# Row statistics by a square root on ScalarE, bias products ahead of the first convolution, and a later issue of the gate weights

**Profile.** How to read it: one execution, slowest core, us unless ns; L and a number is a source line. 1 busy time by engine, 2 the same in 40 slices (tenths; PEclk the granted TensorE clock), 3 DMA queues, 4 the chain that set the end, 5 groups by cost and what they waited for, 6 DMA issues and landing times.

```text
span 50.7 us, 802 instructions; the slowest of 8 cores (50.5 to 50.9 us)
## 1 busy us (share of the span) xinstructions
PE 45.2 (89%) x282; PEld 39.0 (77%) x282; DVE 40.7 (80%) x100; ACT 25.2 (50%) x45; POOL 4.7 (9%) x14
## 2 busy tenths in 40 slices
PE   1999997999799999999999999999999999999000
PEld 1999854764688888899987999988888878998000
DVE  3239999968999999999999899999592494899810
ACT  0270667186999981899102930435405505753300
POOL 4400787400000000000000000000000000000000
PEclk9999999999999999999999999999999999999999
DMA  0499799941389870000000000000000000001441
GB/s 0 119 289 154 194 310 310 281 169 62 71 316 310 268 278 16 0 0 0 0 0 0 0 0 0 13 0 0 0 0 0 0 0 0 0 0 65 141 151 56
DMA packets 1879, 4.53 MB, mean 89 GB/s; under 512 B 210, under 2 KB 1364, under 8 KB 1620
## 3 DMA queue, kind: packets, MB, share of 16 engines
q1 hardware_dynamic: 1584, 4.23, 27.8%
q10 hardware_dynamic: 292, 0.26, 1.8%
HBM read 3.97 MB, written 0.52 MB: 88 GB/s over the span
## 4 chain that ended last, share of the span: by engine, by line
PE 66%; DMA 19%; DVE 4%; SPq 2%; issue 2%; ACT 1%; DVEq 0%
PE bank L592 44%; PE bank L597 19%; DMA w_raw<-w 19%; PE bank L653 2%; SPq L187 2%; DVE w_sum L385 1%; DVE dif L474 1%; ACT tz L284 1%; DVE cand L412 1%; DVE final L418 1%; SPq L188 1%; DVEq L417 0%
## 5 line engine op out<-in xcount | busy, mean ns | idle before, releaser
L602 PE MATMUL bank<-ones 128*128 128x128 f32 x34 | 5.8, 341 | 1.1 <-DVE ones L420 1.0
L602 PEld LDWEIGHTS bank<-ones 128*128 128x128 f32 x34 | 5.4, 251 | 1.2 <-DVE ones L420 1.0
L597 PE MATMUL bank<-dif,w_sum 128*128 128x256 f32 x16 | 3.9, 384 | 0.3 <-DVE dif L474 0.3
L592 PE MATMUL bank<-xa_hi,wa_hi 128*128 128x256 f32 x14 | 4.0, 285 | 0.0
L592 PE MATMUL bank<-xa_lo,wa_hi 128*128 128x256 f32 x14 | 4.0, 285 | 0.0
L592 PE MATMUL bank<-xa_hi,wa_lo 128*128 128x256 f32 x14 | 4.0, 284 | 0.0
L253 ACT ACTIVATE bank<-bank 128x512 f32<-128x512 f32 x4 | 2.1, 590 | 3.4 <-PE bank L653 3.4
L597 PE MATMUL bank<-mask,msg 128*128 128x256 f32 x16 | 3.6, 379 | 0.0
L597 PEld LDWEIGHTS bank<-dif,w_sum 128*128 128x128 f32 x16 | 2.9, 188 | 0.8 <-issue 0.4
L592 PE MATMUL bank<-xb_hi,wb_hi 128*128 128x256 f32 x12 | 3.5, 294 | 0.0
L592 PE MATMUL bank<-xb_hi,wb_lo 128*128 128x256 f32 x12 | 3.4, 286 | 0.0
(11 more groups left out here) (127 smaller groups left out, 126.2 us busy)
## 6 DMA issues: line engine op xcount, KB each, us to landing
w_raw<-w SPq DMA_DIRECT2D x1, 1088.0 KB, 9.5
mask<-mask_t SPq DMA_DIRECT2D x1, 1024.0 KB, 7.1
wg_raw<-wg SPq DMA_DIRECT2D x1, 576.0 KB, 10.4
res<-x_chan SPq DMA_DIRECT2D x1, 512.0 KB, 8.4
out<-final SPq DMA_DIRECT2D x4, 128.0 KB, 1.9
xt<-x_tok ACTq DMA_DIRECT2D x2, 128.0 KB, 3.5
xt<-x_tok SPq DMA_DIRECT2D x2, 128.0 KB, 2.9
first_sb<-first SPq DMA_DIRECT2D x1, 160.0 KB, 5.9
```

The costliest lines, as they stand in the source:

```text
L592: last = pe.matmul(out_, w, x, start=first and q == 0, stop=last_ and q == len(pairs) - 1)
L597: last = pe.matmul(out_, w, x, start=q == 0, stop=q == len(terms) - 1)
L602: pe.matmul(bank[B_WARM][:, 0:P], ones[:], ones[:], start=True, stop=True)
```

**Starting point.**

| | before |
|---|---|
| time, median of 3 (lowest, highest) | 53.29 us (53.02, 53.31) |
| the profiled execution's own time | 52.83 us |
| span of its cores | 50.5 to 50.9 us |
| core 4: PE busy, share of 0 to 8.3 us and of 8.3 to 14 us | 7.26 of 8.30 us, 5.38 of 5.70 us |
| core 4: PE busy, 14 to 36 us | all 22.00 us |
| core 4: DVE busy, 20 to 32.4 us | 11.99 of 12.40 us |
| filter weights, issue to landing, core 4 and core 7 | 8.2 us, 9.5 us |
| gate weights, issue to landing, core 4 | 9.1 us |
| mask, issue to landing, core 4 | 4.8 us, issued at 10.32 us |
| first weights (first_sb), issue to landing, core 4 and core 7 | 4.3 us, 5.9 us (issued at 1.64 us) |

**Computes.**

```python
h = jnp.maximum(_layernorm(x, axis=-1), 0.0)
# in the layer, with x standing for h and xc for its transpose:
h = _bn(_conv1d(xc, conv1_w, 0), bn1_g, bn1_b, bn1_m, bn1_v)
h = jax.nn.relu(h)
h = _bn(_conv1d(h, conv2_w, 8), bn2_g, bn2_b, bn2_m, bn2_v)
x_conv = jnp.transpose(jax.nn.relu(h + xc), (0, 2, 1))
s = x @ w_se.T + b_se
sq = jnp.sum(s * s, axis=-1)
dist = sq[:, :, None] + sq[:, None, :] - 2.0 * jnp.einsum('bnd,bmd->bnm', s, s)
A = jnp.exp(-dist) * mask
msg = jax.nn.relu(x @ w_msg.T + b_msg)
x_nmp = jnp.einsum('bnm,bmd->bnd', A, msg)
x_in = jnp.concatenate([x_conv, x_nmp], axis=-1)
gi = x_in @ w_ih.T + b_ih
gh = x @ w_hh.T + b_hh
r = jax.nn.sigmoid(gi_r + gh_r)
z = jax.nn.sigmoid(gi_z + gh_z)
nn_ = jnp.tanh(gi_n + r * gh_n)
return (1.0 - z) * nn_ + z * x
```

**Patch.** The deviation comes from ScalarE's Sqrt with eps as its bias, and DVE takes the reciprocal; POOL has no part in it any more. DVE scales three tiles of each half and ACT one, instead of two and two in the first half. The two bias products of the messages take their operand in one DVE operation after an ACT copy, with both factors negated; the bias rows' transfer is 32 rows instead of 2 and stands second on ACT's queue, ahead of the fourth group of x. There are 12 warm-up products instead of 17. The gate weights are issued when the filter weights have landed, and the mask when the gate weights have; ACT and DVE come to the gate weights' split later in their order. PE takes the messages of the first half ahead of the transposes of the second. Two small Sqrt and Exp activations stand where their results aren't read. Renamed tiles and semaphores are left out of the diff.

```diff
-WARM_UP, WARM_STATS, WARM_VAR, WARM_RSTD = 13, 1, 1, 2
+WARM_UP, WARM_STATS, WARM_MOMENTS = 10, 1, 1
...
             sp.dma_start(w2_raw[:], w2).then_inc(s_w2, 16)
+            sp.wait_ge(s_w2, 16)
             sp.dma_start(wg_raw[:], wg).then_inc(s_wg, 16)
-            sp.wait_ge(s_w2, 16)
+            sp.wait_ge(s_wg, 16)
             sp.dma_start(mask[:], mask_t).then_inc(s_mask, 16)
...
-            minus_half1 = minus_half[:].unsqueeze(2)
             pool.wait_ge(half_set, 1)
-            for k in range(2):
-                at = half_tiles(k)
-                pool.wait_ge(var_done, k + 1)
-                pool.tensor_tensor(rstd[:, at], var_eps[:, at], minus_half1[:, at], ALU.pow).then_inc(rstd_done, 1)
             pool.wait_ge(affine_chain, 1)
-            pool.tensor_tensor(scale_c[:], tmp_c[:], minus_half[:, 0:2], ALU.pow).then_inc(scale_pow, 1)
+            pool.tensor_tensor(scale_c[:], tmp_c[:], minus_half[:], ALU.pow).then_inc(scale_pow, 1)
...
         def _(act):
-            for g in (1, 3):
+            def fetch_x(g):
                 at = slice(g * GROUP, (g + 1) * GROUP)
                 act.dma_start(xt[:, at], x_tok[g]).then_inc(s_x[g], 16)
-            act.wait_ge(brow_zero, 1)
-            act.dma_start(brow[0:2], bias_rows).then_inc(s_row, 16)
...
+            fetch_x(1)
+            act.dma_start(brow[0:FEAT], bias_rows).then_inc(s_row, 16)
+            fetch_x(3)
...
-            act.wait_ge(mean_done, 1)
-            centre(2)
-            centre(3)
-            act.wait_ge(rstd_done, 1)
-            scaled(2, 1)
-            scaled(3, 2)
-            act.wait_ge(mean_done, 2)
-            centre(7)
-            h_evac(0)
-            act.wait_ge(rstd_done, 2)
-            scaled(7, 3)
-            h_evac(1)
...
+            act.wait_ge(eps_set, 1)
+            act.activation(set_of_sqrt[:], eps[:], ACT.Sqrt)
+            act.wait_ge(s_row, 16)
+            act.wait_ge(brow_zero, 1)
+            act.activation(brow_hi[:], brow[:], ACT.Copy).then_inc(brow_hi_done, 1)
+            for k in range(2):
+                deviation(k)
+                act.wait_ge(mean_done, k + 1)
+                centre(HALF_TILES * k + 3)
+                act.wait_ge(rstd_done, k + 1)
+                scaled(HALF_TILES * k + 3, k + 1)
+                h_evac(k)
             act.wait_ge(affine_chain, 6)
...
             messages_evac(0)
-            act.wait_ge(s_wg, 16)
-            act.activation(wg_hi[:, HID], wg_raw[:, HID], ACT.Copy).then_inc(wg_hi_done, 1)
             messages_evac(1)
...
             act.activation(flat(xa_hi[:, 1:3]), flat(pair_ab[:]), ACT.Copy).then_inc(xa_hi_done, 1)
+            act.wait_ge(s_wg, 16)
+            act.activation(wg_hi[:, HID], wg_raw[:, HID], ACT.Copy).then_inc(wg_hi_done, 1)
             act.wait_ge(s_w2, 16)
...
             act.activation(wg_hi[:, CON:AGG + 1], wg_raw[:, CON:AGG + 1], ACT.Copy).then_inc(wg_hi_done, 1)
+            act.activation(set_of_exp[:], eps[:], ACT.Exp)
...
                 at = half_tiles(k)
-                dve.tensor_scalar(var_eps[:, at], moments[:, at, 1:2], EPS, None, ALU.add).then_inc(var_done, 1)
                 dve.tensor_scalar(minus_mean[:, at], moments[:, at, 0:1], -1.0, None, ALU.mult).then_inc(mean_done, 1)
...
+            def norm_scale(k):
+                dve.wait_ge(std_done, k + 1)
+                dve.reciprocal(rstd[:, half_tiles(k)], std[:, half_tiles(k)]).then_inc(rstd_done, 1)
+                dve.wait_ge(rstd_done, k + 1)
...
             dve.memset(ones[:], 1.0).then_inc(ones_set, 1)
-            dve.memset(brow[:], 0.0).then_inc(brow_zero, 1)
+            dve.memset(eps[:], EPS).then_inc(eps_set, 1)
+            dve.memset(brow[FEAT:2 * FEAT], 0.0)
+            dve.memset(brow[2 * FEAT:P], 0.0).then_inc(brow_zero, 1)
...
             dve.wait_ge(ones_set, 1)
-            dve.tensor_copy(ones_r[:], ones[:]).then_inc(ones_r_set, 1)
+            dve.tensor_scalar(minus_ones[:], ones[:], -1.0, None, ALU.mult).then_inc(minus_ones_set, 1)
...
             norm_stats(2)
+            norm_scale(0)
+            for t in (0, 1, 2):
+                norm_apply(t)
+            dve.wait_ge(brow_hi_done, 1)
+            dve.scalar_tensor_tensor(minus_brow[:], brow_hi[:].bitcast(f32), ident[:, 1:2], brow[:], ALU.mult, ALU.subtract)\
+                .then_inc(brow_set, 1)
             norm_stats(3)
             norm_moments(1)
-            dve.wait_ge(rstd_done, 1)
-            norm_apply(0)
-            norm_apply(1)
-            dve.wait_ge(s_row, 16)
-            dve.tensor_copy(brow_hi[:], brow[:]).then_inc(brow_hi_done, 1)
-            dve.wait_ge(brow_hi_done, 1)
-            dve.tensor_scalar(brow_low_row[:], brow_hi[:].bitcast(f32), ident[:, 1:2], None, ALU.mult)\
-                .then_inc(brow_low_done, 1)
-            dve.wait_ge(brow_low_done, 1)
-            dve.tensor_tensor(brow_parts[:], brow[:], brow_low_row[:], ALU.subtract).then_inc(bias_set, 1)
             dve.wait_ge(s_first, 16)
...
                 .then_inc(affine_chain, 1)
-            dve.wait_ge(rstd_done, 2)
+            norm_scale(1)
             for t in (4, 5, 6):
...
             h_lo_part(0)
-            h_hi_part(1)
+            dve.wait_ge(pad_set, 1)
+            dve.wait_ge(c1_act, 1)
+            dve.tensor_tensor(dif0[:], shifted(c1[:, 0], UC), twice(c1[:, 1, :, 0:UC]), ALU.subtract).then_inc(d0_done, 1)
...
             tap_sum(S23, 2, 3, s23_done)
-            dve.wait_ge(pad_set, 1)
-            dve.wait_ge(c1_act, 1)
-            dve.tensor_tensor(dif0[:], shifted(c1[:, 0], UC), twice(c1[:, 1, :, 0:UC]), ALU.subtract).then_inc(d0_done, 1)
             dve.wait_ge(s01_done, 1)
...
                 .then_inc(pab_done, 1)
+            h_hi_part(1)
             h_lo_part(1)
-            dve.wait_ge(wg_hi_done, 1)
-            low(wg_lo[:, HID], wg_raw[:, HID], wg_hi[:, HID]).then_inc(wg_lo_done, 1)
             dve.wait_ge(xa_hi_done, 1)
...
             low(flat(xa_lo[:, 1:3]), flat(pair_ab[:]), flat(xa_hi[:, 1:3])).then_inc(xa_lo_done, 1)
+            dve.wait_ge(wg_hi_done, 1)
+            low(wg_lo[:, HID], wg_raw[:, HID], wg_hi[:, HID]).then_inc(wg_lo_done, 1)
             dve.wait_ge(wa_hi_done, 2)
...
             base_sum(1)
-            base_sum(2)
             dve.wait_ge(s_mask, 16)
...
                 affinity(b)
+            base_sum(2)
             for c in (1, 2):
...
-            warm(WARM_VAR)
-            pe.wait_ge(rstd_done, 1)
-            warm(WARM_RSTD)
+            pe.wait_ge(mom_done, 1)
+            warm(WARM_MOMENTS)
             pe.wait_ge(ident_set, 1)
-            transpose_x(0, 2)
-            pe.wait_ge(ones_r_set, 1)
-            pe.wait_ge(bias_set, 1)
+            transpose_x(0)
+            pe.wait_ge(minus_ones_set, 1)
+            pe.wait_ge(brow_set, 1)
             for q in range(2):
...
             conv1(0)
-            transpose_x(1, 1)
-            for q in range(2):
-                messages(q, 0)
+            messages(0, 0)
+            transpose_x(1)
+            messages(1, 0)
             conv1(1)
...
-            reset_part(0, HID, hid, first=True)
+            for c in range(2):
+                reset_part(c, HID, hid, first=True)
             pe.wait_ge(wg_lo_done, 2)
-            pe.wait_ge(xcl_done, 1)
-            reset_part(0, CON, con)
-            reset_part(1, HID, hid, first=True)
+            for c in range(2):
+                pe.wait_ge(xcl_done, c + 1)
+                reset_part(c, CON, con)
             pe.wait_ge(agl_done, 2)
-            reset_part(0, AGG, agg, last_=True).then_inc(r_mm, 1)
-            pe.wait_ge(xcl_done, 2)
-            reset_part(1, CON, con)
-            reset_part(1, AGG, agg, last_=True).then_inc(r_mm, 1)
+            for c in range(2):
+                reset_part(c, AGG, agg, last_=True).then_inc(r_mm, 1)
             for c in range(2):
...
                                  np.zeros((P, FIRST_PAD), np.float32)], axis=1),
-        "bias_rows": np.broadcast_to(a["b_msg"], (2, P)),
+        "bias_rows": np.concatenate([np.stack([a["b_msg"]] * 2), np.zeros((FEAT - 2, P), np.float32)]),
         "w2": a["conv2_w"].transpose(1, 2, 0),
```

More of the change, by code:

```diff
@@ L62, in gnn_layer @@
         wse_sb, vcol = first_sb[:, 2 * P:2 * P + FEAT], first_sb[:, 2 * P + FEAT:FIRST]
-        brow, brow_hi, brow_low_row = sb("brow", [P, P]), sb("brow_hi", [P, P], f32r), sb("brow_low_row", [P, P])
-        brow_parts, ones_r = sb("brow_parts", [P, P], f32r), sb("ones_r", [P, P], f32r)
+        brow, brow_hi = sb("brow", [P, P]), sb("brow_hi", [P, P], f32r)
+        minus_brow, minus_ones = sb("minus_brow", [P, P], f32r), sb("minus_ones", [P, P], f32r)
         p_own, p_sum = sb("p_own", [P, QB]), sb("p_sum", [P, 2 * QB])
@@ L72, in gnn_layer @@
         ident, ones = sb("ident", [P, P]), sb("ones", [P, P])
-        minus_half = sb("minus_half", [P, TILES])
+        minus_half = sb("minus_half", [P, 2])
         scale_c, bias_c, tmp_c = sb("scale_c", [P, 2]), sb("bias_c", [P, 6]), sb("tmp_c", [P, 2])
```

(48 more changed lines are left out.)

**After the run.** New time over old: 1.0485, so slower.

The changed kernel took 56.03 us (median of 4; 55.49 to 56.23) against 53.30 us (53.02 to 53.57): the ratio is 1.0485, 95% interval 1.0376 to 1.0595. Ratios leave out executions in which the cores of one die ran longer at a lower clock, so they aren't quite the quotients of the medians. It is slower by 2.7 us, where 1.1 us of gain were forecast. The profiled execution took 55.93 us, and its cores' spans, 50.5 to 50.9 us before, now reach from 50.5 to 54.1 us. What costs the time strikes some cores and spares others.

The account below looks back on a forecast made before the run. The prediction took TensorE to bound the kernel, with VectorE nearly as full. Of 1.1 to 1.3 us gained in the head, about 1.1 us should reach the end: 53.29 - 1.1 = 52.2 us, range 51.7 to 53.1 us.

Parts of the forecast that it names:

- TensorE's fixed order bounds the kernel, and what starts the filter block earlier ends it earlier: TensorE runs without a gap from 14.09 us into the gates, last gate product ending at 47.10 us; an earlier start ends earlier.
- The first half comes 1.1 to 1.3 us sooner: Head: 12 warm-up products end near 5.9 us, root and reciprocal take about 0.5 us; h starts 1.1 to 1.3 us earlier.
- The second half follows about 2.3 us after the first "as before": Head: the second half hangs on VectorE's second statistics, about 2.3 us after the first, unchanged.
- VectorE keeps up: Split for the second filter: ends near 19.5 us against a need at about 20.2 us, though one 0.4 us conversion joins VectorE.
- Nearly all of the gain reaches the filter block, which starts at 12.8 to 13.0 us: Start of the filter block: moves from 14.09 us to 12.8 to 13.0 us, as nearly all the head's gain arrives.
- The gain of the head reaches the end: After the filter block: later slack is over 0.7 us, so about 1.1 us should reach the kernel's end.
- Gate weights and mask late without harm: Later transfers: gate weights land near 12 us and are split after 15 us; the mask has some 10 us to spare.
- the filter weights land sooner: Filter weights' transfer: alone on the queues, they land sooner, which frees core 7; no size given.
- The rival, ScalarE changing tables back and forth between root and evacuations, about 54.7 us: Head: two table loads of 1.3 us swallow the gain, about 54.7 us; strongest way to slower, which had chance 0.08.

**Why the prediction was wrong.**

**The main cause.** The change puts the bias rows' transfer between the two groups of x on ScalarE's queue. The fourth group's issue moves from about 1.15 us to 1.63 us, only 0.5 us ahead of the filter weights (1,088 KB on SyncE's queue), and on core 3, the slowest, it landed at 9.6 us, where the kernel before had it in hand by 4.8 us. With this transfer put back behind both groups (2 rows, and ScalarE's copy of them moved behind its scaling), the kernel came from 56.03 us to 53.33, 53.69 and 53.90 us on three chips; with the filter weights issued only when the group had landed, the changed order ran in 52.91 us; and that order of transfers alone, put into the kernel before, took 59.11 us instead of 53.10 us. The loss is in two parts: the wait itself, and TensorE's clock, which fell to the lower level behind it on three of the eight cores. Eight products whose result isn't read, put into the gap, kept the clock at 1.00 and gave 54.75 us; that is 0.7 us back by the ratios and 1.3 us by the medians.

- **TensorE's fixed order bounds the kernel, and what starts the filter block earlier ends it earlier: held.** The block of 28 products took 6.08 us in both kernels; it began 3.4 us later on core 3 than on core 4 before (17.47 against 14.09 us), and the span of that core is 3.2 us longer (54.1 against 50.9 us).
- **The first half comes 1.1 to 1.3 us sooner: right in kind, somewhat too large.** h was first evacuated at 7.21 us on core 3, where that core had 8.25 us before, and at 7.55 us instead of 8.34 us on core 4, which the forecast was worked out on. The root and the reciprocal took 0.64 us, from 4.74 us to 5.38 us, where about 0.5 us were put. The 12 warm-up products ended at 6.53 us, not near 5.9 us: an average over the old 17 (0.40 us) had been used, but the first dozen cost 0.43 us each, and only the last four or so 0.22 us.
- **The second half follows about 2.3 us after the first "as before": this is the step that failed.** It took the second statistics as bound by VectorE alone and carried the old distance over, although the diff moved one of their inputs to a later place in its queue, next to the largest transfer. The statistics of the fourth group started 6.2 us after those of the first on core 3 (9.61 against 3.42 us), and the second evacuation of h 5.3 us after the first. Even with the group in time the distance did not stay: with the transfer put back it was 2.75 us, against 2.32 us before. The diff puts four message products (0.45 us) ahead of the second transposes, and they were missing behind them, where TensorE now waits for ScalarE's evacuation. The forecast had no term for that; what it costs is an estimate from the chains of waits, as no run put that order back alone.
- **VectorE keeps up: held, though not by the times given.** With the transfer put back TensorE went from the filter block into the gates without a wait, although the split for the second filter ended at 20.0 to 20.6 us instead of near 19.5 us.
- **Nearly all of the gain reaches the filter block, which starts at 12.8 to 13.0 us: wrong.** With the transfer put back the block began at 13.08 to 13.62 us on the eight cores, against 13.63 to 14.09 us before; beside a second trace of the kernel before on one chip, at 12.97 to 13.99 us against 13.44 to 14.38 us. That is 0.4 to 0.5 us, by the medians and by the latest cores, not 1.1 to 1.3 us: about 0.95 us are gained at the first evacuation of h (median over the cores), and most of the difference is the 0.43 us by which the second evacuation lags.
- **The gain of the head reaches the end: wrong as well, and hidden behind the first error.** With the transfer put back, the last operation of the slowest core started 0.7 us earlier (47.45 against 48.16 us), a smaller gain than the 1.1 us forecast, but the four outputs took up to 5.0 us from first to last packet instead of 3.2 us, and the kernel took 53.3 to 53.9 us. A DMA packet of 8,192 bytes of kind "instruction" lay among the outputs wherever they took over 3.3 us and nowhere else; that it slows them is argued, not shown.
- **Gate weights and mask late without harm: held.** With the gate weights issued as before, the kernel with the transfer put back took 53.58 us instead of 53.69 us. The gate weights landed at 14.0 us on core 3 of the changed kernel, not near 12 us, but were split only at 20.29 us. That the filter weights land sooner was also right (10.44 us against 10.94 us on core 3), but small.
- **The rival, ScalarE changing tables back and forth between root and evacuations, about 54.7 us: did not occur.** One load of 1.28 us stood at 2.11 us and one at 27.81 us, behind the last split, and neither is on the chain of waits of the slowest core. The Trainium skill, "ScalarE: Activation LUTs", section "Table sets: the hidden batching unit", says that cheap functions such as relu, copy and identity are in every set; by this the trace agrees, as no load stands between the root and the plain evacuations.

**What to carry to other kernels.**

When a diff moves a transfer, work out for each transfer what is issued before it and within half a microsecond behind it: a small early input that slips next to a large one can land nearly as late as the large one, as 128 KB did here beside 1,088 KB. Where a diff moves products across a wait, look at what they covered. Issue everything that the head needs before the first large transfer, and the small things that can wait last. And judge a head's gain by the end of the last output, not by the last compute operation.

**What the hardware showed that was not expected.**

- Two transfers issued 0.46 us apart on two queues, 128 KB and 1,088 KB, landed nearly together, at 9.6 and 10.4 us on core 3. Both have 128 packets of rows, of 1,024 and 8,704 bytes. On the other cores the small one landed between 7.2 and 9.5 us.
- On core 3 TensorE's clock fell to 1.2 GHz behind two stretches of 2 us with 1.49 and 0.51 us of work, and cost 1.55 us over the next three pieces (4.34 us, against 2.79 us for the same pieces on core 0, at 1.00). Core 5, with 1.42 and 1.05 us of work there, kept its clock, and core 4, with 1.67 and 0.76 us, didn't.
- Edits of a few instructions move an 8 KB instruction packet from 24 us to 48 us or behind the end. Where it fell among the outputs (32 core traces) it took 0.7 to 2.3 us instead of 0.3 to 0.6 us (40 core traces), and they took 3.3 to 5.0 us instead of 3.1 to 3.2 us.
- In one execution of 242.86 us every matmul ran several times longer, the 24 warm-up records of core 0 in 16.48 us instead of the 5.49 us of core 3 in the changed kernel, while the granted clock read 1.00 and the other engines kept their times.
